# GpSimd makes the drive of every fourth state of a Mamba scan, from a copy of the B row in SBUF

### What is the reference?

```python
delta = softplus(dt @ dt_proj_w.T + dt_proj_b)
dA  = exp(delta[..., None] * A)
dBu = delta[..., None] * Bm[:, :, None, :] * u[..., None]      # the "drive" of each state
def step(h, inp):
    dA_t, dBu_t, C_t = inp
    h = dA_t * h + dBu_t
    y = einsum('bdn,bn->bd', h, C_t)
    return (h, y)
```

### What was edited?

States 1, 5, 9 and 13 of each turn get their drive from GpSimd. For them TensorE spreads the B row into one of the two C banks, in one bank instead of two, ScalarE copies it to a new buffer `b_sb` in SBUF, and GpSimd multiplies `dtu` by it into a new buffer `driven` in SBUF. VectorE's scan of these four states reads `driven` in SBUF where it read PSUM; their multiply on VectorE is gone. In program order GpSimd makes the drive of state 1 ahead of `hc` of state 0, and those of 5, 9 and 13 right behind `hc` of 2, 6 and 10. The first C rows now wait for `abs_z` and `one_plus` instead of `dtu`.

```diff
--- before.py
+++ after.py
@@ -124,6 +124,9 @@
         bc_hi = sb("bc_hi", [32, TOK], BF16)
         bc_r, dtl = sq[0:32, :], rs[0:RANK, :]
         c_sb = (sq, rs)
+
+        b_sb = sb("b_sb", [128, TOK])
+        driven = sb("driven", [128, HALF, TOK])
         a_neg = sb("a_neg", [128, 2, HALF, NS])
         dA = sb("dA", [128, 2, HALF, SEQ, L])
         arena = sb("arena", [128, 4096])
@@ -212,6 +215,20 @@
         DRIVE, C_BANK = (0, 2), (6, 7)
 
 
+        POOL_STATES = (1, 5, 9, 13)
+        OWN_STATES = [n for n in range(NS) if n not in POOL_STATES]
+
+        ROWS = [("b", POOL_STATES[0])]
+        for _n in range(NS):
+            ROWS.append(("c", _n))
+            if _n >= 2 and _n + 2 in POOL_STATES:
+                ROWS.append(("b", _n + 2))
+
+        def copied_before(r):
+
+            return sum(k == "c" for k, _ in ROWS[:r + 1]), sum(k == "b" for k, _ in ROWS[:r + 1])
+
+
 
         NORMS = 7
         CENTRE, MEAN = [0] * 6 + [7] * 2, [1] * 6 + [6] * 2
@@ -269,6 +286,14 @@
                 for l in range(2):
                     turn = g * 2 + l
 
+                    def drive(s):
+                        pool.wait_ge(S("b_copied"), turn * len(POOL_STATES) + POOL_STATES.index(s) + 1)
+                        pool.tensor_tensor(driven[:, :, :], dtu[:, :, :],
+                                           b_sb[:, :].unsqueeze(1).broadcast_to([128, HALF, TOK]),
+                                           ALU.mult).then_inc(S("driven"), 1)
+
+                    pool.wait_ge(S("dtu"), turn + 1)
+                    drive(POOL_STATES[0])
                     for n in range(NS):
                         pool.wait_ge(S("c_copied"), turn * NS + n + 1)
                         pool.wait_ge(S("scan"), turn * NS + n + 1)
@@ -277,6 +302,8 @@
                         pool.tensor_tensor(hc[:, n % 2, :, :], hs[:, n % 2, :, :],
                                            c_sb[n % 2][:, :].unsqueeze(1).broadcast_to([128, HALF, TOK]),
                                            ALU.mult).then_inc(S("hc"), 1)
+                        if n + 3 in POOL_STATES:
+                            drive(n + 3)
 
 
         @block.tensor
@@ -331,30 +358,43 @@
                     mm.then_inc(S("summed"), 1)
 
 
-                def b_row(n):
-                    if n >= 2:
-                        pe.wait_ge(S("scan"), turn * NS + n - 1)
+                def b_row(k):
+
+                    n = OWN_STATES[k]
+                    if k >= 2:
+                        pe.wait_ge(S("scan"), turn * NS + OWN_STATES[k - 2] + 1)
                     for h in range(HALF):
-                        mm = pe.matmul(ps[:, DRIVE[n % 2] + h, :], sel[:, n, :], bcs[:, :], start=True, stop=True)
+                        mm = pe.matmul(ps[:, DRIVE[k % 2] + h, :], sel[:, n, :], bcs[:, :], start=True, stop=True)
                     mm.then_inc(S("b_row"), 1)
 
-                def c_row(n):
-                    if n >= 2:
-                        pe.wait_ge(S("c_copied"), turn * NS + n - 1)
-                    pe.matmul(ps[:, C_BANK[n % 2], :], sel[:, NS + n, :], bcs[:, :], start=True,
-                              stop=True).then_inc(S("c_row"), 1)
+                def row(r):
+
+                    kind, n = ROWS[r]
+                    if r >= 2:
+                        cs, bs = copied_before(r - 2)
+                        if ROWS[r - 2][0] == "c":
+                            pe.wait_ge(S("c_copied"), turn * NS + cs)
+                        else:
+                            pe.wait_ge(S("b_copied"), turn * len(POOL_STATES) + bs)
+                    pe.matmul(ps[:, C_BANK[r % 2], :], sel[:, n if kind == "b" else NS + n, :], bcs[:, :], start=True,
+                              stop=True).then_inc(S("row"), 1)
 
                 b_row(0)
                 b_row(1)
                 pe.wait_ge(S("seeded"), turn + 1)
                 add_up(-1)
-                pe.wait_ge(S("dtu"), turn + 1)
-                c_row(0)
-                c_row(1)
+                pe.wait_ge(S("abs_z"), turn + 1)
+                pe.wait_ge(S("one_plus"), turn + 1)
+                row(0)
+                row(1)
+                row(2)
                 for n in range(NS - 1):
+                    if n in OWN_STATES and OWN_STATES.index(n) + 2 < len(OWN_STATES):
+                        b_row(OWN_STATES.index(n) + 2)
                     if n + 2 < NS:
-                        b_row(n + 2)
-                        c_row(n + 2)
+                        row(ROWS.index(("c", n + 2)))
+                    if n + 4 in POOL_STATES:
+                        row(ROWS.index(("b", n + 4)))
                     pe.wait_ge(S("hc"), turn * NS + n + 1)
                     add_up(n)
                 pe.wait_ge(S("hc"), turn * NS + NS)
@@ -694,14 +734,21 @@
                 act.wait_ge(S("one_plus"), turn + 1)
                 act.activation(lb, u1, ACT.Ln).then_inc(S("ln_z"), 1)
                 act.preload_act_table_set(LOG_EXP)
-                act.wait_ge(S("delta"), turn + 1)
-                def copy_c(n):
-
-                    act.wait_ge(S("c_row"), turn * NS + n + 1)
+                def copy_row(r):
+
+                    kind, n = ROWS[r]
+                    act.wait_ge(S("row"), turn * len(ROWS) + r + 1)
+                    if kind == "b":
+                        if n > POOL_STATES[0]:
+                            act.wait_ge(S("driven"), turn * len(POOL_STATES) + POOL_STATES.index(n))
+                        act.activation(b_sb[:, :], ps[:, C_BANK[r % 2], :], ACT.Copy).then_inc(S("b_copied"), 1)
+                        return
                     if n >= 2:
                         act.wait_ge(S("hc"), turn * NS + n - 1)
-                    act.activation(c_sb[n % 2][:, :], ps[:, C_BANK[n % 2], :], ACT.Copy).then_inc(S("c_copied"), 1)
-
+                    act.activation(c_sb[n % 2][:, :], ps[:, C_BANK[r % 2], :], ACT.Copy).then_inc(S("c_copied"), 1)
+
+                copy_row(0)
+                act.wait_ge(S("delta"), turn + 1)
                 for n in range(NS):
                     if n >= 2:
                         act.wait_ge(S("scan"), turn * NS + n - 1)
@@ -709,7 +756,9 @@
                         ins = act.activation(dA[:, n % 2, m, :, 1:], seqs(dl[:, m, :])[:, :, 1:], ACT.Exp,
                                              scale=a_neg[:, l, m, n:n + 1])
                     ins.then_inc(S("decay"), 1)
-                    copy_c(n)
+                    copy_row(ROWS.index(("c", n)))
+                    if n >= 2 and n + 2 in POOL_STATES:
+                        copy_row(ROWS.index(("b", n + 2)))
 
             def experts(l, g, last=None, weigh=None):
                 def copy_gates(e):
@@ -900,17 +949,22 @@
                 dve.wait_ge(S("dtu"), turn + 1)
                 for n in range(NS):
 
-                    at = DRIVE[n % 2]
-                    dve.wait_ge(S("b_row"), turn * NS + n + 1)
-                    dve.tensor_tensor(ps[:, at:at + HALF, :], ps[:, at:at + HALF, :], dtu[:, :, :],
-                                      ALU.mult).then_inc(S("dbu"), 1)
-                    dve.wait_ge(S("dbu"), turn * NS + n + 1)
+                    if n in POOL_STATES:
+                        drive = driven[:, :, :]
+                        dve.wait_ge(S("driven"), turn * len(POOL_STATES) + POOL_STATES.index(n) + 1)
+                    else:
+                        k = OWN_STATES.index(n)
+                        at = DRIVE[k % 2]
+                        drive = ps[:, at:at + HALF, :]
+                        dve.wait_ge(S("b_row"), turn * len(OWN_STATES) + k + 1)
+                        dve.tensor_tensor(drive, drive, dtu[:, :, :], ALU.mult).then_inc(S("dbu"), 1)
+                        dve.wait_ge(S("dbu"), turn * len(OWN_STATES) + k + 1)
                     dve.wait_ge(S("decay"), turn * NS + n + 1)
                     if n >= 2:
                         dve.wait_ge(S("hc"), turn * NS + n - 1)
                     dve.tensor_tensor_scan(hs[:, n % 2, :, :].rearrange("p h t -> p (h t)"),
                                            dA[:, n % 2, :, :, :].rearrange("p h s t -> p (h s t)"),
-                                           ps[:, at:at + HALF, :].rearrange("p h t -> p (h t)"),
+                                           drive.rearrange("p h t -> p (h t)"),
                                            0.0, ALU.mult, ALU.add).then_inc(S("scan"), 1)
                 dve.wait_ge(S("summed"), (turn + 1) * (NS + 1))
                 dve.wait_ge(S("z_silu"), turn * HALF + HALF)
```

### Where does the old version spend its time?

One profiled execution on the slowest core, in us unless ns is written; L12 is line 12 of the kernel. 1 busy time (PEld: TensorE's weight loads), 2 busy tenths in 40 slices (PEclk: granted clock), 3 DMA queues, 4 the chain that ended last, 5 costly groups with the idle time before them and its releaser, 6 DMA issues.

```text
span 2012.7 us, 23675 instructions
## 1 busy us (share of the span) xinstructions
PE 1626.4 (81%) x8680; PEld 720.0 (36%) x8680; DVE 1010.8 (50%) x1414; ACT 858.8 (43%) x1371; POOL 303.2 (15%) x136
## 2 busy tenths in 40 slices
PE   5798877787798767867888777877987778899998
PEld 1244432342244422322344322422444324444343
DVE  6833338738724349459333487377243494422221
ACT  4433436236344345255334263363343452444444
POOL 1600003303300006006000024034000061000000
PEclk9999988998999989999999889979999889999999
DMA  6000000000000000000000000000000000000000
GB/s 249 1 6 1 1 1 0 4 2 1 6 1 1 1 1 1 4 2 0 6 1 1 1 0 4 2 1 5 1 1 1 1 0 1 1 0 6 5 0 10
DMA packets 3114, 16.69 MB, mean 8 GB/s; under 512 B 464, under 2 KB 976, under 8 KB 2256
## 3 DMA queue, kind: packets, MB, share of 16 engines
q0 software_dynamic: 576, 8.39, 1.0%
q1 hardware_dynamic: 2416, 6.71, 1.0%
HBM read 14.05 MB, written 1.05 MB: 7 GB/s over the span
## 4 chain that ended last, share of the span: by engine, by line
PE 54%; DVE 24%; POOL 7%; issue 7%; ACT 7%; DMA 0%; POOLq 0%; DVEq 0%; ACTq 0%; SPq 0%
PE ps L402 10%; PE ps L385 10%; POOL arena L277 7%; DVE arena L911 7%; PE ps L478 5%; DVE ps L905 4%; PE ps L456 4%; PE ps L501 3%; DVE mx L963 3%; PE ps L482 2%; PE ps L329 2%; PE ps L300 2%; PE ps L315 2%; PE ps L306 1%; PE ps L297 1%
## 5 line engine op out<-in xcount | busy, mean ns | idle before, releaser
L329 PE MATMUL ps<-arena,pw 128*128 128x512 f32 x512 | 268.9, 650 | 103.1 <-POOL arena L277 103.1
L277 POOL TENSOR_TENSOR arena<-arena,sq 128x1024 f32<-128x1024 f32 x64 | 150.4, 2350 | 1277.7 <-DVE arena L911 1276.9
L911 DVE TENSOR_TENSOR_SCAN arena<-dA,ps 128x1024 f32<-128x1024 f32 x128 | 292.7, 2287 | 4.4
L385 PE MATMUL ps<-arena,moe_out 128*128 128x512 f32 x512 | 267.8, 605 | 12.8 <-ACT arena L727 12.8
L727 ACT ACTIVATE arena<-ps 128x512 f32<-128x512 f32 x256 | 152.6, 597 | 280.4 <-PE ps L402 280.3
L947 DVE TENSOR_TENSOR arena<-ps,arena 128x512 f32<-128x512 f32 x64 | 44.3, 692 | 328.3 <-ACT arena L719 290.1
L762 ACT ACTIVATE arena<-ps 128x512 f32<-128x512 f32 (+1 forms) x256 | 136.5, 593 | 142.9 <-PE ps L482 101.7
L963 DVE TENSOR_REDUCE mx<-ps 128x16 f32<-128x2048 f32 (+1 forms) x64 | 119.5, 1867 | 149.3 <-PE ps L456 149.3
L709 ACT ACTIVATE dA<-shared,a_neg 128x508 f32<-128x508 f32 x256 | 169.7, 710 | 38.2 <-DVE arena L911 26.8
L329 PEld LDWEIGHTS ps<-arena,pw 128*128 128x128 f32 x512 | 94.0, 202 | 238.5 <-POOL arena L277 168.0
L277 POOL TENSOR_TENSOR arena<-arena,rs 128x1024 f32<-128x1024 f32 x64 | 150.4, 2349 | 73.3 <-DVE arena L911 71.8
(11 more groups left out here) (253 smaller groups left out, 1784.5 us busy)
## 6 DMA issues: line engine op xcount, KB each, us to landing
moe_in<-w_in POOLq DMA_DIRECT2D x2, 2048.0 KB, 12.5
moe_out<-w_out POOLq DMA_DIRECT2D x2, 2048.0 KB, 16.8
pw<-params SPq DMA_DIRECT2D x1, 2169.0 KB, 13.4
x_in<-x_t SPq DMA_DIRECT2D x5, 256.0 KB, 3.0
out<-even_result SPq DMA_DIRECT2D x4, 256.0 KB, 2.3
sel<-selectors SPq DMA_DIRECT2D x1, 768.0 KB, 8.6
pw<-params SPq DMA_DIRECT2D x1, 682.0 KB, 6.4
ctx_in<-ctx_t SPq DMA_DIRECT2D x4, 154.0 KB, 2.2
```

Of the source, the lines that this page charges most:

```text
L277: pool.tensor_tensor(hc[:, n % 2, :, :], hs[:, n % 2, :, :], c_sb[n % 2][:, :].unsqueeze(1).broadcast_to([128, HALF, TOK]), ALU.mult).then ...
L329: mm = pe.matmul(ps[:, 4 + h, :], ident, yacc[:, h, :] if n < 0 else hc[:, n % 2, h, :], start=(n < 0), stop=(n == NS - 1))
L385: mm = pe.matmul(ps[:, 2 + e % 2, :], moe_out[:, l, e, f, :], gelu[:, i % 4, :], start=(f == 0), stop=(f == SLICES - 1))
L911: dve.tensor_tensor_scan(hs[:, n % 2, :, :].rearrange("p h t -> p (h t)"), dA[:, n % 2, :, :, :].rearrange("p h s t -> p (h s t)"), ps[:, ...
```

### How long did it take before?

| what | value |
|---|---|
| time, median of 3 runs (lowest to highest) | 2014.6 us (2013.19 to 2015.37) |
| the profiled execution's own time, its span | 2014.54 us, 2012.7 us |
| TensorE matmul busy | 1626.4 us (81%) |
| VectorE busy | 1010.8 us (50%) |
| ScalarE busy | 858.8 us (43%) |
| GpSimd busy | 303.2 us (15%) |
| mean granted TensorE clock | 0.946 of full speed |

### Faster or slower?

Slower: a run takes 1.6% more time than it did.

| | before | with the change |
|---|---|---|
| time, median (lowest to highest) | 2014.28 us (2013.19 to 2015.37, 4 runs) | 2045.75 us (2043.27 to 2050.36, 4 runs) |
| span of the profiled execution | 2012.7 us | 2041.6 us |
| mean granted TensorE clock | 0.946 | 0.931 |

The ratio is 1.0157, with a 95% interval of 1.0139 to 1.0176: the change costs about 31 us.

What follows compares the result with a forecast made beforehand. VectorE was taken to bound the scan stage, never idle there. Exclusion would lose 2 to 5.3 us a turn, 16 to 42 over 8 turns; 33 was taken, giving 2047 us, range 2008 to 2062.

Steps and rivals of the forecast that it cites:

- The main cause: Scan stage, states 1, 5, 9, 13: a scan with both operands in SBUF and a GpSimd operation were assumed to exclude each other.
- the sum: Loss over the scan stages: 2 to 5.3 us a turn, 16 to 42 over 8 turns, 33 taken.
- The two prices: States 5, 9, 13: four-state cycle of 14.4 us (scan first) or 15.5 (GpSimd first) against 13.8, losing 0.6 or 1.7.
- State 1 loses 0.2 us: State 1 of each turn: about 0.2 us lost, since hc of state 0 waits out its scan.
- The rival, 1992 us without exclusion: Scan stage without exclusion: 2.8 us saved a turn, 22 in all, 1992 us; chance of faster 0.17.
- three GpSimd operations in a row: Rival's states 5, 9, 13: 7.05 us and handoffs still hold up the scan, leaving about 0.55 us saved each.
- ScalarE and TensorE have room: Scan stage: claimed that these two engines have room under the change; no size given.

### Why was the prediction right, and where it was not?

The forecast was 2047 us (2008 to 2062), and the kernel took 2045.75. The main cause held. That the number came within 1.3 us is in part luck: the sum gave a loss of 16 to 42 us, out of which 33 was picked without a reason for the mix, and several of its terms were off.

**The main cause** is that a VectorE scan with both operands in SBUF and a GpSimd multiply exclude each other, for the whole of one operation. The change gives 32 scans such an operand. In the changed kernel each of them, or the `hc` multiply beside it, takes 4.1 to 4.4 us instead of 2.3. With only that operand read from PSUM (a B row that lies there, so these states compute something else), and GpSimd still making all drives, the kernel took 1999.3 us, 46 us less. With only that operand moved to SBUF in the kernel before, and no work moved, it took 2054.8 us, 41 us more. The Trainium skill, page "SBUF — State Buffer", section "Who interferes with whom", has it that a VectorE instruction with two SBUF inputs contends with a GpSimd one that reads SBUF; for the scan the traces agree, at 3553 ns instead of 2287 in the plainest case.

**The two prices: 0.6 us for four states if the scan goes first, 1.7 us if GpSimd does.** Both orders occurred: in the 24 states where the order was open, GpSimd was first 10 times and the scan 14. Four states had taken 13.8 us, and 14.2 from state 2 to 6 in most turns. Where the scan was first they took 14.1 to 14.5 us, a loss of 0.3 to 0.7 (once 15.4, in the first turn). Where GpSimd was first they took 16.2 to 16.6, a loss of 2.0 to 2.8. So the first price was right or too large, and the second too small. At the forecast's own prices these orders would have cost 27 us (8 x 0.2 + 14 x 0.6 + 10 x 1.7); the scan stages grew by 31.2. With the register operation described below gone, GpSimd was first all 24 times, and at states 9 and 13 the four states took 15.1 us, a loss of 1.3; the kernel took 2057.4 us, where the sum had 2056 (2014.3 + 42) for that case. The scan stages of that kernel grew by 37.7 us, so this number too agrees better than its parts. The same section of the Trainium skill's page "SBUF — State Buffer" says that the order of issue, and not the shape of the operation, decides who blocks. The traces agree: the same pair showed a scan of 4.36 us beside an `hc` of 2.37, and a scan of 2.29 beside an `hc` of 4.29.

**State 1 loses 0.2 us.** Its scan was first in all 8 turns and `hc` of state 0 took 4.2 us; the scan of state 2 began 6.7 us after that of state 0, where it began 6.9 before. The multiply of state 1 is gone from between them, and the stretched `hc` takes back all of it but 0.2 us: a gain instead of a loss. The forecast took a scan behind a scan to begin when the first ended; it begins 2.20 us after the first's start (40.87 and 43.07), though each takes 2.27 to 2.29.

**The rival, 1992 us without exclusion, was mis-sized.** With the PSUM operand alone the kernel took 1999.3 us, a gain of 15 where the forecast had 22, since the scans then stood idle 16.8 us behind their multiplies. With the PSUM operand and without the register operation it took 1980.5 us, a gain of 34. The forecast took 1.2 us for a multiply that goes, and about 0.6 us of it back in each of states 5, 9 and 13 for three GpSimd operations in a row. The period goes from 3.45 to 2.20 us, so 1.25 goes, and such operations follow each other every 2.30 us, not 2.35 and a handoff. The scans there waited 8.6 us in all 24 states together, and not 14.

**What the sum did not have: the register operation between multiply and scan.** The change counts two semaphores to 12 a turn, where the others count to 16. The second value is worked out between the two instructions, and the wait for `hc` stands behind it; 66 scans began 0.19 us behind their multiply: 12.6 us of idle time, where the kernel before had 0.03 us each time. Without exclusion, removing it brought 19 us. With exclusion it brought nothing (2057.4 us against 2045.75), since the delay had let the scan go first at states 9 and 13.

**"ScalarE and TensorE have room"** was wrong of TensorE. In the changed kernel 20 of the `hc` waited for the sum on TensorE, 25.9 us in all, and none had before; VectorE's multiplies waited 8.1 us for B rows, 2.0 us before. While an `hc` is stretched TensorE has little to do, and in the third turn its granted clock was 0.50 of full speed then (1.2 GHz); the sum that followed took 3.41 us at a mean of 0.59, and the next one at full clock 1.88. Over a turn's scan stage the mean granted clock was 0.82 to 0.87, against 0.90 to 0.93 before. All 10 states in which GpSimd was first come three states behind an `hc` that had waited 1.2 us or more for the sum, so this wait seems to choose the order as well, and to be part of why those states cost more than 1.7 us; no run isolates it. In the kernel with neither exclusion nor register operation such waits are there too (sums 17.7 us, B rows 4.8 us), and it is still 34 us faster than before. What the lower clock alone costs was not isolated.

### What carries over to other kernels?

Work moved from VectorE to GpSimd through SBUF is not free for VectorE: look whether the consumer now has two SBUF operands while GpSimd reads SBUF, and put one operand in PSUM if it does. (The run that showed what this is worth read a row that lay in PSUM already; what it costs to get the right drive there was not measured.) Where two engines exclude each other, the price hangs on which of them asks first, and an unrelated saving of 0.2 us can turn that round; so test the saving with and without the exclusion. When a loop's waits count to different totals, look in the trace for a register operation between two dependent instructions, where it and the waits behind it run only once the first is done; raising one count by 2 where a step is skipped keeps them on one value.

### What did the runs show of the hardware?

- A scan of 128x1024 float32 with both operands in SBUF takes 2.26 to 2.29 us when it has the turn, as with one in PSUM (2.26 to 2.29). The form costs nothing by itself; the exclusion is for a whole operation, and the blocked one ends 2.1 to 2.2 us after the other (a scan from 496.47 to 498.62, an `hc` from 511.80 to 513.93).
- The blocked time is booked as busy time of the blocked instruction, not as a wait: the share of busy VectorE fell only from 50% to 49% while the kernel got slower. The sign is a duration with two values for one shape.
- GpSimd's next operation, if it waits for nothing, starts 2.30 us after the one before it (491.80 and 494.10), ahead of a VectorE instruction that was waiting for that one (494.26).
- A register operation that carries the wait for the multiply, with a bare wait behind it, delays the scan from 0.03 to 0.19 us after the multiply's end (multiply's end 506.95, then 506.98, 507.07 and the scan at 507.13).
- The sum on TensorE (4 matmuls of 128x512 float32) took 3.41 us with a mean granted clock of 0.59, behind a wait of 2.85 us for a stretched `hc`, and 1.88 us at a clock of 1.00.
